# Token blocks of an attention and mixture-of-experts layer: small products spread over two PSUM banks and put into shared groups

### What is the reference?

```python
q, k, v = (proj(Wq, bq), proj(Wk, bk), proj(Wv, bv))
alpha = 0.9 * sigmoid(silu(x @ Wg1 + bg1) @ Wg2 + bg2) + 0.1
scores = einsum('bhncd,bhnkd->bhnck', qc, kc) / sqrt(D)          # chunks of C = 64
intra = einsum('bhnck,bhnke->bhnce', softmax(where(causal, scores, -inf)), vc)
def step(S, inp):                                                # token by token
    q_t, k_t, v_t, a_t = inp
    inter_t = einsum('bhd,bhde->bhe', q_t, S)
    S = a_t[..., None] * S + k_t[..., None] * v_t[..., None, :]
    return (S, inter_t)
x = x + (inter + intra)
x = x + _moe_forward(layernorm(x), ...)   # 64 experts, top 8, capacity 256, and a shared expert
```

### What was edited?

The outputs and the turned probabilities now share a tile of two banks, `ot_pt`. The outputs go into both banks (one for each chunk of a tile), and so do the state products. The score products of units 1, 2 and 3 are cut into halves of 32 columns of the array. `scores`, `outputs` and `state_updates` become shared groups: scores with the state products, scores with the outputs of the unit two before, and the outputs of units 2 and 3 together. The last of these has one copy on ScalarE where there were two. The second half of the turned input gets a job in the four rotating banks. The order of work in `step` and the assignment of jobs to banks are new, on GpSimd as well.

```diff
 JOBS = {
-    "Ka": (2, 1), "ATr0": (1, 0), "Kb": (0, 1), "Qb": (3, 1), "V0": (1, 1), "ATr1": (2, 0), "V1": (0, 1), "X2Ta": (3, 0),
-    "X2Tb": (2, 0), "RL": (3, 0), "GU0": (1, 0), "RLT": (3, 0), "KTok0": (2, 1), "KTok1": (3, 1), "GU1": (0, 0), "DK": (1, 1),
-    "GU2": (2, 0), "G1": (3, 2), "Qa": (0, 2), "DN0": (2, 0), "G2a": (1, 2), "G2b": (0, 2), "DN1": (3, 0)}
+    "Kb": (0, 1), "ATr0": (1, 0), "Qb": (3, 1), "V0": (1, 1), "V1": (2, 1), "ATr1": (3, 0), "X2Ta": (0, 0), "X2Tb": (3, 0),
+    "RL": (0, 0), "GU0": (3, 0), "RLT": (1, 0), "KTok0": (0, 1), "KTok1": (2, 1), "GU1": (1, 0), "XT1": (2, 2), "GU2": (3, 0),
+    "DK": (0, 1), "G1": (2, 2), "Qa": (1, 2), "DN0": (3, 0), "G2a": (0, 2), "G2b": (1, 2), "DN1": (2, 0), "Ka": (3, 2)}
 ORDER = list(JOBS)
...
         sa = ctx.enter_context(nc.psum_tensor("sa", [P, 2, 512], f32))
-        pt_bank = ctx.enter_context(nc.psum_tensor("pt_bank", [P, 512], f32))
-        ot_bank = ctx.enter_context(nc.psum_tensor("ot_bank", [P, 512], f32))
+        ot_pt = ctx.enter_context(nc.psum_tensor("ot_pt", [P, 2, 512], f32))
...
-        XT_BANK = (sa[:, 0, :], pt_bank[:, :])
+        XT_BANK = (sa[:, 0, :], bank[JOBS["XT1"][0]][:, :])
         S_COLS, A_COLS = slice(0, 4 * C), slice(4 * C, 8 * C)
-        COUNTS = ot_bank[0:E, 2 * P:2 * P + TB]
+        PT = ot_pt[:, 1, :]
+        COUNTS = ot_pt[0:E, 0, 2 * P:2 * P + TB]
         def bank_of(job):
             return bank[JOBS[job][0]]
+        def dk_of(c):
+            b = bank_of("DK") if c % 2 == 0 else PT
+            return b[:, (c // 2) * P:(c // 2 + 1) * P]
         def pieces_of(w, chunks, width):
...
-            def state_updates(t, odd):
+            def state_updates(t):
                 pe.wait_ge(ktok_ready.sem, t.value(ktok_ready))
                 pe.wait_ge(v_ready.sem, t.value(v_ready))
-                if odd == 0:
-                    b = take("DK", t)
-                else:
-                    b = bank_of("DK")
-                    pe.wait_ge(dk_filled.sem, t.value(dk_filled, 0))
+                pe.wait_ge(ot_evac.sem, t.value(ot_evac, back=1))
+                take("DK", t)
                 apart(pe, pe_apart)
-                rows = slice(C * odd, C * odd + C)
-                for c in range(odd, NCH, 2):
+                for tile in range(NT):
                     for h in range(H):
                         g, r = divmod(h, 4)
-                        col = (c * KC + g) * D
-                        last = nc.tensor.matmul(b[D * r:D * r + D, col:col + D],
-                                                KTok[rows, c // 2, h * D:(h + 1) * D],
-                                                V[rows, c // 2, h * D:(h + 1) * D], start=True, stop=True)
+                        for odd in range(2):
+                            rows = slice(C * odd, C * odd + C)
+                            last = nc.tensor.matmul(dk_of(2 * tile + odd)[D * r:D * r + D, g * D:(g + 1) * D],
+                                                    KTok[rows, tile, h * D:(h + 1) * D],
+                                                    V[rows, tile, h * D:(h + 1) * D], start=True, stop=True)
                 last.then_inc(dk_filled.sem, 1)
-            def scores(t, u):
+            def decayed_product(t, u, other, gl, kh, r):
                 tile, half = divmod(u, 2)
...
+                cc = (r // 2) ^ other
+                rows, g, at = slice(D * r, D * r + D), 2 * half + gl, (2 * tile + cc) * C
+                part, col = C * cc + HC * kh, A_COLS.start + (2 * gl + r // 2) * C
+                return nc.tensor.matmul(sa[part:part + HC, r % 2, col + HC * kh:col + C],
+                                        KD[rows, g, at + HC * kh:at + HC * kh + HC],
+                                        QD[rows, g, at + HC * kh:at + C], start=True, stop=True)
+            def score(t, u, gl, cc, r, first, count):
+                tile, half = divmod(u, 2)
+                rows, g, at = slice(D * r, D * r + D), 2 * half + gl, (2 * tile + cc) * C
+                part, col = C * (r // 2) + first, S_COLS.start + (2 * gl + cc) * C
+                return nc.tensor.matmul(sa[part:part + count, r % 2, col:col + C],
+                                        QT[t.buf][rows, g, at + first:at + first + count],
+                                        KT[t.buf][rows, g, at:at + C], start=True, stop=True)
+            def scores_wait(t, u):
                 if u == 0:
                     pe.wait_ge(qd_ready.sem, t.value(qd_ready))
...
                     pe.wait_ge(xl_ready.sem, t.next().value(xl_ready, 0))
                 pe.wait_ge(a_masked.sem, t.value(a_masked, u - 1))
                 apart(pe, pe_apart)
...
+            def decayed_half(t, u, other):
+                for gl in range(2):
+                    for kh in range(2):
+                        for r in range(4):
+                            last = decayed_product(t, u, other, gl, kh, r)
+                return last
+            def scores_alone(t, u):
+                scores_wait(t, u)
+                decayed_half(t, u, 0).then_inc(a_half.sem, 1)
+                for gl in range(2):
+                    for cc in range(2):
+                        for r in range(4):
+                            last = score(t, u, gl, cc, r, 0, C)
+                last.then_inc(s_filled.sem, 1)
+                pe.wait_ge(a_half.sem, t.value(a_half, u))
                 apart(pe, pe_apart)
+                decayed_half(t, u, 1).then_inc(scored.sem, 1)
+            def scores_first(t, u):
+                scores_wait(t, u)
+                decayed_half(t, u, 0).then_inc(a_half.sem, 1)
+                for gl in range(2):
+                    for cc in range(2):
+                        for first in (0, HC):
+                            for r in range(4):
+                                last = score(t, u, gl, cc, r, first, HC)
+                last.then_inc(s_filled.sem, 1)
+            def outputs_weighed(t, units):
+                pe.wait_ge(w_ready.sem, t.value(w_ready, units[-1]))
+                pe.wait_ge(ot_evac.sem, t.value(ot_evac, min(units[0], 2) - 1))
+                apart(pe, pe_apart)
+                for u in units:
+                    tile, half = divmod(u, 2)
+                    for gl in range(2):
+                        for r in range(4):
+                            h, pair = 4 * (2 * half + gl) + r, 2 * (r % 2) + gl
+                            col, x = (2 * (u % 2) + gl) * C, C * (r // 2)
+                            for cc in range(2):
+                                rows = slice(C * cc, C * cc + C)
+                                nc.tensor.matmul(ot_pt[D * r:D * r + D, cc, col:col + C], V[rows, tile, h * D:(h + 1) * D],
+                                                 WT[u % 2][rows, pair, x:x + C],
+                                                 start=(u == units[0] and gl == 0), stop=False, skip_group_check=True)
+            def output_state(t, u, cc, gl, r):
+                tile, half = divmod(u, 2)
+                g, c, col = 2 * half + gl, 2 * tile + cc, (2 * (u % 2) + gl) * C
+                return nc.tensor.matmul(ot_pt[D * r:D * r + D, cc, col:col + C], R[D * r:D * r + D, c, g, :],
+                                        QD[D * r:D * r + D, g, c * C:(c + 1) * C], start=False, stop=(gl == 1 and u % 2 == 1),
+                                        skip_group_check=True)
+            def scores_and_state(t):
+                scores_first(t, 1)
+                state_updates(t)
+                pe.wait_ge(s_filled.sem, t.value(s_filled, 1))
+                apart(pe, pe_apart)
+                decayed_half(t, 1, 1).then_inc(scored.sem, 1)
+            def scores_and_outputs(t, u):
+                v = u - 2
+                scores_first(t, u)
+                outputs_weighed(t, (v,))
+                pe.wait_ge(s_filled.sem, t.value(s_filled, u))
+                if v == 0:
+                    pe.wait_ge(r_ready.sem, t.value(r_ready, 1))
+                apart(pe, pe_apart)
+                for i in range(4):
+                    for r in range(4):
+                        scored_last = decayed_product(t, u, 1, i // 2, i % 2, r)
+                    if i == 3:
+                        scored_last.then_inc(scored.sem, 1)
+                    for r in range(4):
+                        last = output_state(t, v, i // 2, i % 2, r)
+                last.then_inc(ot_filled.sem, 1)
+            def outputs_last(t):
+                outputs_weighed(t, (2, 3))
+                pe.wait_ge(r_ready.sem, t.value(r_ready, 3))
+                apart(pe, pe_apart)
+                for u in (2, 3):
+                    for i in range(4):
+                        for r in range(4):
+                            last = output_state(t, u, i // 2, i % 2, r)
+                last.then_inc(ot_filled.sem, 1)
             def turn_probs(t, u):
                 pe.wait_ge(p_ready.sem, t.value(p_ready, u))
```

(267 more changed lines are left out.)

245 lines of the change are left out of this document (57 added, 188 removed).

### What did one profiled run look like?

The page is one execution under the profiler, slowest core; times in us unless marked ns, Lnnn a source line. Parts: engine busy times, 40 slices in busy tenths (PEclk is TensorE's granted clock), DMA queues, the critical chain, the costliest instruction groups (busy, mean ns, idle before and its releaser), DMA issues. The chain is left out here.

```text
span 4364.0 us, 182275 instructions
## 1 busy us (share of the span) xinstructions
PE 4248.8 (97%) x73868; PEld 3810.1 (87%) x73868; DVE 3487.8 (80%) x7674; ACT 2288.0 (52%) x7515; POOL 1332.7 (31%) x1266
## 2 busy tenths in 40 slices
PE   7999999999999999999999999999999599999998
PEld 6888888888888888888888888888888499999998
DVE  6878887877878888787888888787887588888887
ACT  4455555444544454445554545444544166666665
POOL 2222222222222222222222222222222266666666
PEclk8999999999999999999999999999999699999999
DMA  2110011101111001011011111111011399999997
GB/s 72 33 39 33 33 35 37 33 33 33 33 38 33 33 33 33 33 33 39 33 33 33 38 33 33 38 33 33 33 33 34 123 255 267 266 268 269 267 271 188
DMA packets 195679, 357.32 MB, mean 82 GB/s; under 512 B 17856, under 2 KB 94016, under 8 KB 194992
## 3 DMA queue, kind: packets, MB, share of 16 engines
q1 hardware_dynamic: 161488, 268.55, 18.5%
q0 software_dynamic: 33632, 79.73, 8.2%
HBM read 242.95 MB, written 107.50 MB: 80 GB/s over the span
## 5 line engine op out<-in xcount | busy, mean ns | idle before, releaser
L521 POOL TENSOR_TENSOR RI<-PV,AL 128x512 f32<-128x512 f32 x64 | 78.5, 1226 | 2568.2 <-DVE PV L1352 2568.2
L645 ACT ACTIVATE PR<-PR,MX 128x64 f32<-128x64 f32 x2048 | 681.2, 338 | 0.0
L855 PE MATMUL bank<-XBh,wsguh 128*128 128x256 f32 x1536 | 444.0, 289 | 0.0
L2026 PE MATMUL ebank<-XH,WH 128*128 128x256 f32 x1536 | 431.0, 281 | 6.4 <-DVE XL L2108 6.4
L856 PE MATMUL bank<-XBl,wsguh 128*128 128x256 f32 x1536 | 431.1, 281 | 0.0
L857 PE MATMUL bank<-XBh,wsgul 128*128 128x256 f32 x1536 | 430.9, 281 | 0.0
L2026 PE MATMUL ebank<-XH,WL 128*128 128x256 f32 x1536 | 429.9, 280 | 0.0
L2026 PE MATMUL ebank<-XL,WH 128*128 128x256 f32 x1536 | 429.9, 280 | 0.0
L645 ACT ACTIVATION_READ_ACCUMULATOR PR<-PR,MX 128x1 f32 x2048 | 393.5, 192 | 0.0
L2101 DVE TENSOR_TENSOR WL<-WS,WH 128x768 fp32r<-128x768 f32 (+1 forms) x455 | 371.0, 840 | 16.2
L653 ACT ACTIVATE OTs<-ot_bank 128x256 f32<-128x256 f32 x256 | 97.5, 381 | 527.8 <-PE ot_bank L1013 527.8
(11 more groups left out here) (231 smaller groups left out, 13310.0 us busy)
## 6 DMA issues: line engine op xcount, KB each, us to landing
WS<-in_L_ffn_w_gate_dram SPq DMA_DIRECT2D x65, 768.0 KB
WS<-in_L_ffn_w_up_dram SPq DMA_DIRECT2D x65, 768.0 KB
WS<-in_L_ffn_w_down_dram SPq DMA_DIRECT2D x65, 768.0 KB
norm_rows<-XR SPq DMA_DIRECT2D x64, 576.0 KB, 3.5
X<-in_L_attn_x_dram SPq DMA_DIRECT2D x64, 512.0 KB, 3.6
out_dram<-X SPq DMA_DIRECT2D x64, 512.0 KB, 3.0
CR<-token_counts,count_at POOLq DMA_INDIRECT x136
XG<-norm_rows,row_at POOLq DMA_INDIRECT x132
```

Of the source, the lines that this page charges most:

```text
L521: nc.gpsimd.tensor_tensor(inverse[:, :, 0:half], PV[:, :, :], running[:, :, HC:half:-1], ALU.mult).then_inc(folded.sem, 1)
L645: ins = nc.scalar.activation(PR[b][:, j, :], PR[b][:, j, :], ACT.Exp, bias=MX[b][:, j:j + 1], scale=1.0, accum_out=SU[b][:, j:j + 1])
L855: nc.tensor.matmul(out, sh, mh, start=first, stop=False)
L2026: last = nc.tensor.matmul(bank[HID[m]][:, a * CAP:(a + 1) * CAP], w, x[odd][:, c, :], start=(c == 0 and i == 0), stop=(c == KC - 1 and i = ...
```

### What were the times without the change?

| what | value |
|---|---|
| median of three runs | 4361.56 us (4354.8 to 4362.07) |
| profiled execution, span | 4364.0 us |
| TensorE busy, share of the span | 4248.8 us, 97% |
| VectorE busy | 3487.8 us, 80% |
| ScalarE busy | 2288.0 us, 52% |
| GpSimd busy | 1332.7 us, 31% |
| one exponential on ScalarE and the read of its sum | 338 ns and 192 ns |

### What was expected?

TensorE was taken to bound the token blocks. Outputs save 2.2 us and halved scores lose 0.36 us a block, net 1.9 us or 120 us over 64 blocks, less 10 us for waits: 4250 us, range 4180 to 4345.

### Faster or slower?

Change in run time: +12.6%.

The kernel after takes 4910.86 us, the median of four runs (4909.18 to 4916.2), beside 4361.12 us before: a ratio of 1.126 (95% interval 1.1245 to 1.1272). It is 12.6% slower. The 550 us are 8.6 us in each of the 64 blocks.

What follows compares the result with a forecast made beforehand.

Steps and rivals of the forecast that it cites:

- TensorE was taken as the limit: Token blocks: TensorE busy 3178.56 of 3200 us, VectorE 2551 us, so only TensorE's own time can be saved.
- The sum: Outputs at 11.6 ns a record: 64 records a unit in 0.74 us instead of 1.30, saving 2.2 us over four units.
- The halved scores: Score products of three units cut in two: 64 records in 0.74 us instead of 0.62, losing 0.36 us a block.
- Net, 1.9 us a block: Token blocks: output saving less the score loss, 120 us over 64 blocks; nothing booked for state products.
- 10 us were taken off for new waits: Turned probabilities, half of the outputs and half of the state products share one bank: 10 us off the saving.
- The strongest way to slower: Unit 0's weights queue on VectorE behind unit 1's softmax; a 3 us stall each block gives near 4430 us; slower 0.13.

Runs made afterwards that it cites:

- the three edits together: Kernel after with score products whole, large projections between parts of the shared groups on TensorE, and second normalisation in its old order: 4584.24 us, 1.052 of before.

### Why was the prediction wrong?

The prediction was 4250 us (4180 to 4345), faster; the time is 4910.86 us, 12.6% slower than before.

**The main cause.** TensorE ran out of instructions. They come in packets of 16,384 bytes, called pages here, one for every 253 instructions that the trace shows on TensorE (256 by the bytes). The change puts the small products into shared groups: scores with state products are 256 matmul records, each with its weight load, so 512 instructions or two pages in about 3 us. A page was requested at the shortest every 3.4 us and was used 2.4 us (median) after the request. So TensorE stopped within the groups: this one took 5.7 us in the median block, 3.0 without its gaps. In all 4.95 us a block went in gaps that end behind a page's arrival (page gaps), beside 0.2 us before, more than half of the 8.6 us that a block became longer. Of the 174 gaps for which the profile names no releaser, 169 end 1.2 to 1.6 us after a page landed.

Three runs support it. With score products whole again, 192 instructions fewer a block, these gaps fell to 2.8 us and the time to 4734 us. With the same matmuls and large projections between them the gaps fell to 1.8 us and the time to 4791 us. The old kernel with nothing but its own small products moved together, its other engines' orders as they were, took 4713 us instead of 4364, with 1.6 us a block of these gaps. The Trainium skill, in "Runtime: NRT & Kernel Launch", section "Instruction fetch mechanics", says that the sequencer fetches the next 16 KiB block of 256 instructions while it runs the current one, and that the cost of crossing a block is mostly hidden. The packets of 16,384 bytes agree. That it is hidden holds for the kernel before (0.2 us a block) and not for the one after (4.95 us); there the measurement decides.

**The clock.** The gaps cost a second time; the forecast had no term for it. In the kernel before, the clock fell to 1.2 GHz for 6.8 us within two gaps of 2.25 and 2.68 us at 914 to 919 us, and that block took 59.7 us instead of 52.2. In the kernel after, each of the 56 falls of the clock between 200 and 3300 us came right behind gaps of TensorE. The kernel after spends 5.3 us of each block at 1.2 GHz; its mean grant is 0.96 beside 1.00. The nine blocks there (of 61) that kept 2.4 GHz need 51.7 us without their gaps, the mean 53.2: about 1.5 us a block. With the three edits together 1.7 us a block are left at half clock.

**The second loss: waits on VectorE.** The new order on GpSimd starts the decayed queries just when VectorE normalises the second tile of the residual. That operation took 2.38 us in the median instead of 0.55, in each of 59 blocks it ended 0.28 us after GpSimd's decayed queries, and TensorE waited 1.8 us a block for it. With the old order of these operations it took 0.55 us again, the wait went from 107 to 8 us and the time fell by 68 us to 4843 us; a new wait of 30 us for GpSimd's decayed keys took up part of the gain. The Trainium skill, in "SBUF — State Buffer", section "SBUF: two separate sides", calls the port pair of VectorE and GpSimd an exclusive lock that an operation holds to its end; the normalisation of 2.38 us beside GpSimd's 2.17 us agrees. Other waits, for the gate and for the probabilities that TensorE turns, make up most of the other 1.3 us of gaps in a block.

**Point by point.**

- TensorE was taken as the limit, as long as no other engine holds it up: right for the kernel before. Its own instruction supply wasn't considered, and page gaps went from 0.2 to 4.95 us a block. This is the step that failed.
- The sum took 11.6 ns a record, measured over groups of 32 records, as a rate that longer groups would keep, and put it down to more parts and two banks. That step failed too. The score products of the kernel before went to two banks as well, and took 19 ns. Where no page was missing, the weighted outputs of units 2 and 3 took 0.77 us for 64 records (12 ns) and their state parts 1.03 us for 64 (16 ns). Two units' outputs thus took 1.80 us instead of 2.60, a saving of 0.80 us where 1.12 was forecast. Why the state parts took 16 ns is not shown.
- The halved scores were booked at 0.12 us a unit; they took 0.82 us for 0.62, so 0.20. That they fill pages was not seen, and undoing them was worth 177 us.
- Net, 1.9 us a block were forecast to be saved. In blocks at full clock the work outside the gaps fell by 0.6 us (52.3 to 51.7). The mechanism, more parts and two banks at once, gave a gain; its size was a third, and the gaps took it many times over.
- 10 us were taken off for new waits in all; beside the page gaps, 3.1 us a block were spent in other gaps, or about 190 us over the run.
- The strongest way to slower, weights of unit 0 behind the softmax of unit 1, gave 4430 us. That wait is small: 11 us for weights in all. TensorE did come to wait for VectorE, but elsewhere, and this was not the main loss.

**What stays open.** With whole scores, spread groups and the old order of the second normalisation the kernel takes 4584 us, 222 us over before. Its gaps are then mostly waits for the gate (93 us) and for the probabilities to be turned (52 us). An order without these waits, which would show what the two banks are worth by themselves, wasn't tried.

### What carries over to other kernels?

Where an engine runs through many short instructions, count instructions per microsecond over a page of 256, and not only their durations: here a page was used 2.4 us (median) after its request, and requests were 3.4 us apart at the least in the kernel after, 3.1 us over all kernels run. Keep long instructions between short ones, and don't cut a matmul in two for more parallel parts where it stands in a dense group: making the score products whole again gave back 177 us here. Idle time put down to issue in the middle of a loop without waits is the sign to look for; lay the packets of the instruction queue beside it, since the same word also stood at 58 gaps that were a wait for GpSimd's decayed keys.

### What did the runs show of the hardware?

- Eight row and column parts in two banks started quickest at the beginning of a group: 32 records of state products began between 1041.05 and 1041.22 us, some 5 ns apart. Later in the same group, from 1042.93 to 1043.26 us, two began every 17 ns, so 8 ns a record, beside 9 ns for the state products before (64 began from 1006.46 to 1007.02 us).
- A page's packet took 0.99 to 1.07 us in the median of each kernel run here, and in the gaps that ended behind a page TensorE resumed 1.2 to 1.6 us after it landed.
- In the old kernel with packed groups, TensorE ran at 1.2 GHz for 5.1 us a block although its gaps came to only 3.3 us: much half clock with little idle time. There too each of the 58 falls of the clock between 200 and 3300 us came right behind a gap.
